# Score products of the next step joined to the softmax-weight products of a step

**Trace summary.** The page is one execution under the profiler, slowest core; times in us unless marked ns, Lnnn a source line. Parts: engine busy times, 40 slices in busy tenths (PEclk is TensorE's granted clock), DMA queues, the critical chain, the costliest instruction groups (busy, mean ns, idle before and its releaser), DMA issues.

```text
span 626.7 us, 8348 instructions; the slowest of 8 cores (623.4 to 626.7 us)
## 1 busy us (share of the span) xinstructions
PE 606.7 (97%) x3236; PEld 506.6 (81%) x3236; DVE 386.9 (62%) x677; ACT 256.4 (41%) x428; POOL 178.7 (29%) x130
## 2 busy tenths in 40 slices
PE   7898999999899999999999999999999999999995
PEld 4677778888788888888888888888887988888884
DVE  4778879797765757366672666736679442333335
ACT  4446453435423432536424364333644341333311
POOL 0000000000300540535533355415652652444300
PEclk8999999999999999999999999999999999999998
DMA  8634344231340311201130112301230433331002
GB/s 232 217 134 129 107 135 134 68 101 35 117 153 1 100 35 68 67 2 67 36 101 31 38 33 70 101 0 68 69 102 0 114 123 102 100 101 35 0 1 67
DMA packets 22134, 50.02 MB, mean 80 GB/s; under 512 B 1744, under 2 KB 10064, under 8 KB 21456
## 3 DMA queue, kind: packets, MB, share of 16 engines
q1 hardware_dynamic: 13264, 41.10, 20.5%
q10 hardware_dynamic: 8832, 8.39, 4.2%
HBM read 44.24 MB, written 5.24 MB: 79 GB/s over the span
## 4 chain that ended last, share of the span: by engine, by line
PE 84%; DVE 7%; DMA 3%; ACT 2%; issue 2%; POOL 1%; SPq 0%; ACTq 0%; DVEq 0%; POOLq 0%
PE bank L56 13%; PE bank L58 13%; PE bank L57 13%; PE bank L1263 4%; PE bk_ab L56 3%; PE bk_ab L57 3%; PE bk_ab L58 3%; PE bk_ov L1300 2%; PE bk_ok L1426 2%; PE bank L1268 2%; DMA proj<-w2t 2%; PE bk_ov L56 2%; PE bk_ov L58 2%; PE bk_ov L57 2%; PE bk_u L56 2%
## 5 line engine op out<-in xcount | busy, mean ns | idle before, releaser
L485 POOL TENSOR_TENSOR pack_lo<-stage,pack_hi 128x1024 fp32r<-128x1024 f32 x50 | 119.7, 2419 | 317.4 <-ACT pack_hi L535 298.9
L535 ACT ACTIVATE pack_hi<-stage 128x1024 fp32r<-128x1024 f32 x66 | 66.8, 1044 | 13.5 <-PE bk_ov L58 9.6
L56 PE MATMUL bank<-pack_hi,x_hi 128*128 128x512 f32 x124 | 52.5, 424 | 0.0
L58 PE MATMUL bank<-pack_hi,x_lo 128*128 128x512 f32 x124 | 48.9, 394 | 0.0
L57 PE MATMUL bank<-pack_lo,x_hi 128*128 128x512 f32 x124 | 48.6, 392 | 0.0
L56 PE MATMUL bank<-x_hi,pack_hi 128*128 128x512 f32 x116 | 45.6, 393 | 0.9 <-POOL pack_lo L485 0.9
L58 PE MATMUL bank<-x_hi,pack_lo 128*128 128x512 f32 x116 | 45.2, 390 | 0.0
L57 PE MATMUL bank<-x_lo,pack_hi 128*128 128x512 f32 x116 | 45.1, 389 | 0.0
L755 DVE TENSOR_TENSOR proj<-proj 128x1024 f32<-128x1024 f32 x32 | 38.9, 1220 | 2.9 <-DMA proj<-w2t 2.9
L56 PE MATMUL bank<-ws_hi,pack_hi 128*128 128x512 f32 x88 | 34.8, 395 | 2.7 <-DVE gate L783 2.4
L57 PE MATMUL bank<-ws_lo,pack_hi 128*128 128x512 f32 x88 | 34.3, 390 | 0.0
(11 more groups left out here) (328 smaller groups left out, 1625.5 us busy)
## 6 DMA issues: line engine op xcount, KB each, us to landing
stage<-w SPq DMA_DIRECT2D x16, 512.0 KB, 4.5
stage<-wkv SPq DMA_DIRECT2D x12, 512.0 KB, 4.1
stage<-x_pre SPq DMA_DIRECT2D x11, 512.0 KB, 3.7
proj<-w2t ACTq DMA_DIRECT2D x4, 1024.0 KB, 5.9
w2f<-rows ACTq DMA_DIRECT2D x4, 1024.0 KB, 5.5
stage<-wg SPq DMA_DIRECT2D x8, 512.0 KB, 3.3
stage<-wo SPq DMA_DIRECT2D x8, 512.0 KB, 4.8
stage<-w2f SPq DMA_DIRECT2D x8, 512.0 KB, 4.1
```

Source lines behind the costliest of these rows:

```text
L56: pe.matmul(out, a_hi, b_hi, start=(start and n == 0), stop=False)
L58: last = pe.matmul(out, a_lo, b_hi, start=False, stop=(stop and n == len(terms) - 1))
L485: pool.tensor_tensor(lo[:, at], stage_of(name)[0][:, at], hi[:, at], ALU.subtract).then_inc(pack_ready, 1)
L535: act.activation(parts(name)[0][:, span(name)], raw[:, span(name)], ACT.Copy).then_inc(pack_hi_ready, 1)
```

**Old kernel.**

| | us |
|---|---|
| median of three runs | 630.41 |
| lowest of the three | 629.55 |
| the profiled execution's own time | 628.9 |
| its span, slowest core (others 623.4 to 626.0) | 626.7 |
| TensorE busy | 606.7 (97%) |
| VectorE busy | 386.9 (62%) |
| ScalarE busy | 256.4 (41%) |
| GpSimd busy | 178.7 (29%) |
| L1397, start of the first and of the last product | 179.9, 466.5 |

**Computes.**

```python
z = cumlogsumexp(s)                    # s: [T, 64] slots
g = exp(z_prev - z); p = exp(s - z)
# first scan:  state hk [64 (key), 64 (slot)]
hk = hk * g + k[:, None] * p;          ok = (q / 8) @ hk
pv = softmax(ok)
# second scan: state hv [64 (slot), 128 (value)]
hv = hv * g[:, None] + p[:, None] * v; ov = pv @ hv
o  = rmsnorm(ov) * g_norm_weight * silu(gate);  y = o @ Wo
x  = layernorm(x + y);  x = layernorm(x + ffn(x))
```

**Modification.** The four score products of a step (two pairs, two heads each) are put in a function. In the first step of each group (c = 0) they stay where they were. For the other 12 steps they are issued one step earlier, right ahead of the products e by pvT of the step before, and they no longer stand between the transposes of L1389 and of L1404. The wait of the score products on `ep_ready` stays only where c is 0.

```diff
+            def score_products(t):
+
+                for a in range(PAIRS):
+                    for e in range(2):
+                        r = slice(M * e, M * e + M)
+                        mm = pe.matmul(bk_ab[e][:, 0, a, :], kT[r, a, t], qT[r, a, t], start=True, stop=True)
+                mm.then_inc(qk_done, 1)
...
-                if n:
-                    pe.wait_ge(ep_ready, 2 * n)
-                for a in range(PAIRS):
-                    for e in range(2):
-                        r = slice(M * e, M * e + M)
-                        mm = pe.matmul(bk_ab[e][:, 0, a, :], kT[r, a, t], qT[r, a, t], start=True, stop=True)
-                mm.then_inc(qk_done, 1)
+                if c == 0:
+                    if n:
+                        pe.wait_ge(ep_ready, 2 * n)
+                    score_products(t)
                 if c:
                     pe.wait_ge(hv_ready, 2 * updates(g, c))
...
+                if c < NC - 1:
+                    score_products(slice((c + 1) * P, (c + 2) * P))
                 pe.wait_ge(pvT_ready, n + 1)
```

**Predicted.** The prediction took TensorE to bound the kernel. Over 12 steps, 0.50 us added less 0.02 us saved gave +5.8 us, perhaps one absorbed by waits elsewhere: forecast 636.0 us, range 631.5 to 639.0 us.

**Effect.** Run time went up by 0.71%.

| | before | after |
|---|---|---|
| median of six runs, us | 629.56 | 643.76 |
| lowest, us | 628.71 | 633.62 |
| profiled execution, us | 628.9 | 634.13 |
| its span, slowest core, us | 626.7 | 631.7 |
| ratio after to before | | 1.0071, 95% interval 1.0055 to 1.0087 |

Three of the six executions after had the cores of one die at a lower clock and took 653 to 715 us; the ratio leaves such executions out, and the other three took 633.6 to 634.2 us. So the change costs 0.71% of 629.6 us, 4.5 us (3.5 to 5.5 us): no change by the 2% measure, and a small loss that is clear of the noise. The traces put it into the steps: on core 0, from the first e transposes of the steps to the last e by pvT product, it is 295.4 us before (178.4 to 473.8) and 300.3 us after (179.7 to 480.0), 4.9 us more.

What follows compares the result with a forecast made beforehand.

Steps and rivals of the forecast that it cites:

- TensorE bounds the kernel where the change acts: In the steps: TensorE carries 84% of the chain that ended last, VectorE 7%, with hardly a gap between products.
- Closing the old place saves 0 to 0.05 us a step: Between e and zT transposes: without the score products TensorE waits for VectorE's hv updates, so only 0 to 0.05 us is saved.
- The new place adds 0.50 us a step: At the e by pvT products: eight joined half-row products at about 0.063 us each add about 0.50 us a step.
- Joining pays entry and exit once: At the new place: eight products cost 0.50 us joined against 0.65 us at the old place plus some 0.10 us gap.
- The masks of the scores gain nothing by earlier scores: On VectorE: the masks of qk start at 274.48, behind its own row sums, so earlier scores gain nothing.
- Stops may bring the granted clock down, 650 us: In the steps: 0.7 us stops lower the clock 5% over 290 us, adding about 14 us; chance of slower 0.03.

**Why the prediction was right.**

The main cause of the measured loss (ratio 1.0071, 4.5 us): the score products had covered a wait. In this kernel TensorE writes the zT transposes over the products that VectorE adds to the state hv, so it has to wait for that update, and VectorE starts on it only when TensorE's own value products end. Before, the stretch of score products lay in that time. Moved away, it leaves TensorE standing for 7.2 us in 12 waits, where no product had waited for this update before, while the products cost 0.45 us a step at their new place. With these products left out of the 12 steps altogether the kernel took 0.9995 of the time before: taking them away there saves nothing. With the zT transposes moved back behind three other products, and VectorE's masks of the scores ahead of its row sums, so that neither the wait for hv nor the one for the masks holds TensorE, the same joined stretch ran at 0.9984 (0.9974 to 0.9994): the loss was the waits. That it gained no more is in part a third wait: in four of the 12 steps the ok products then wait for a copy by ScalarE, 1.7 us in all. This is read from the trace, and no run tests it.

Point by point:

- "TensorE bounds the kernel where the change acts": right. It was busy 299.2 of 300 us of the steps before.
- "Closing the old place saves 0 to 0.05 us a step": right, 0.04 us on average. From the e transposes to the zT transposes it was 0.96 us before and 0.90 us after, in the last step of each group 1.12 us in both. That is 8 x 0.06 = 0.5 us in all.
- "The new place adds 0.50 us a step": the kind is right, the size a little high. The joined stretch of sixteen takes 1.09 us, that of eight took 0.64 us: 0.45 us, and 0.40 us by the times with and without the products. The prediction took the mean pace of one stretch from its first product to its last (0.44 us for seven), and in that mean is the slow first pair, 0.21 us until the next; behind it a pair follows every 0.11 us, in the joined stretch throughout (269.36, 269.47, 269.58). Of the 1.9 us between the forecast of 636.0 us and the 634.1 us of the runs this term makes 0.6 us and the old place 0.3 us; 0.9 us come from the time before, taken as 630.4 us where the executions it is now compared with have 629.55 us. With the measured terms the sum is 12 x 0.45 - 0.5 = 4.9 us, against 4.5 us by the times and 4.9 us by the steps in the traces.
- "Joining pays entry and exit once": right, and worth more than said. The prediction put a lone stretch at 0.75 us and so the gain at 0.25 us a step. With the same products moved but with 128-row products between the two stretches the kernel took 1.0153 of the time before, and a lone stretch cost 0.83 us. The Trainium skill, page "TensorEngine Tiling (Array Packing)", section "Key Properties", states that a change of tiling mode, unlike a change of tile within one, drains TensorE. The traces here agree in kind, though they show the price and not the drain itself: eight half-row products cost 0.83 us among full-row ones and 0.45 us next to other half-row ones.
- "The masks of the scores gain nothing by earlier scores": right for this kernel, since they follow VectorE's row sums. But that sentence stopped one step short. The masks are a second wait right behind the first. When only the first was filled, by the later zT transposes, 4.3 us in 12 waits for the masks appeared and the ratio was still 1.006 (1.004 to 1.008). With the masks first and the transposes at their place it was 1.0069. Neither edit alone gives back more than 0.1%; both together give the whole loss back. The expectation of about 627 us for the first edit alone failed on this.
- "Stops may bring the granted clock down, 650 us": did not come about. The granted clock in the steps is 1.00 before and after.

**What to carry to other kernels.**

Before work is moved away from between two instructions of the bounding engine, look at what the second of them waits for: if its releaser ends just before it starts, the work in between is cover, and moving it turns it into a stop of the same length. Then follow the releaser's engine one instruction further, to the next thing it owes; here filling the first wait alone only showed the second, and filling both showed a third. Grouping products of the same shape is worth having, but only once something else fills the gap they leave.

**What the runs showed of the hardware.**

- A stretch of eight products on 64 rows by 128 columns costs 0.83 us when products on 128 rows stand on both sides, and 0.45 us when it follows another such stretch (1.09 us for sixteen against 0.64 us for eight). The difference of 0.38 us lies at the two ends of a stretch: 0.17 us more ahead of its first product (267.42 to 267.73 with the products, 265.88 to 266.02 without), 0.10 us more from the first pair to the second (0.21 us, where later pairs follow every 0.11 us), and 0.10 us more from the last pair to the next full-row product (0.21 us, 268.25 to 268.46 in the kernel before).
- TensorE resumed 0.05 us after the update it waited for had ended (275.40 to 275.45), so a wait costs its own length, and little more, at this point. At the ok products the pair took 0.33 us to the next group after a wait (276.48 to 276.81) against 0.22 us without one (277.12 to 277.34 in the changed kernel).
- 7.6 us of standing in 305 us of steps, 7.2 of them in 12 pieces of 0.5 to 0.7 us, left the granted clock at 1.00.
